# A head-sum table of 64 columns instead of 16 in the attention of a hybrid layer

**Profile.** How to read it: one execution, slowest core, us unless ns; L and a number is a source line. 1 busy time by engine, 2 the same in 40 slices (tenths; PEclk the granted TensorE clock), 3 DMA queues, 4 the chain that set the end, 5 groups by cost and what they waited for, 6 DMA issues and landing times.

```text
span 119.0 us, 2300 instructions; the slowest of 8 cores (116.0 to 119.0 us)
## 1 busy us (share of the span) xinstructions
PE 105.7 (89%) x857; PEld 95.4 (80%) x857; DVE 78.9 (66%) x224; ACT 54.6 (46%) x122; POOL 41.3 (35%) x76
## 2 busy tenths in 40 slices
PE   0077899999997899999995999999999999999991
PEld 0067799999995588989874897989799998798991
DVE  0058488946897994685656778996454834488972
ACT  0170756639999544019415539660261101187500
POOL 6263066899389200095361500220312001202200
PEclk9999999999999999999999999999997559999999
DMA  1883289400000000000000000000000000000001
GB/s 44 100 187 139 57 289 402 179 0 3 3 6 0 0 0 0 6 0 0 0 6 0 0 0 0 6 0 3 0 0 6 0 0 0 0 0 0 6 0 44
DMA packets 2365, 4.41 MB, mean 37 GB/s; under 512 B 537, under 2 KB 1329, under 8 KB 2226
## 3 DMA queue, kind: packets, MB, share of 16 engines
q1 hardware_dynamic: 1616, 3.77, 10.9%
q10 hardware_dynamic: 738, 0.50, 1.4%
HBM read 4.13 MB, written 0.13 MB: 36 GB/s over the span
## 4 chain that ended last, share of the span: by engine, by line
PE 65%; DVE 13%; ACT 8%; DMA 7%; issue 3%; POOL 1%; ACTq 1%; DVEq 0%
PE convB L1168 7%; DMA win_dt<-in_wdt 7%; PE stateEven L1264 6%; PE convA L1168 5%; PE stateOdd L1506 4%; PE stateEven L1256 3%; PE convC L1168 2%; PE turnA L1168 2%; PE small L1506 2%; PE small L1197 2%; PE stateOdd L1256 2%; PE convC L1413 2%; PE stateOdd L1579 2%; PE turnB L1168 2%; PE convA L1283 2%
## 5 line engine op out<-in xcount | busy, mean ns | idle before, releaser
L364 POOL TENSOR_TENSOR lr<-lv,minus_half 128x1 f32<-128x1 f32 (+1 forms) x10 | 7.5, 749 | 20.2 <-DVE lv L974 16.8
L1264 PE MATMUL stateEven<-WxT 128*128 128x256 f32 x73 | 13.4, 338 | 0.0
L1264 PEld LDWEIGHTS stateEven<-WxT 128*128 128x128 f32 x73 | 11.8, 238 | 0.1
L493 POOL TENSOR_SCALAR xc<-xc 128x512 f32<-128x512 f32 x4 | 2.5, 613 | 19.0 <-ACT xc L699 19.0
L770 DVE BATCH_NORM_STATS2 bst<-x 128x6 f32<-128x128 f32 x16 | 3.5, 280 | 7.7 <-DMA x<-in_x 7.7
L1168 PE MATMUL convB<-WxT,hT 128*128 128x256 f32 x48 | 7.0, 290 | 0.4 <-DVE xc L850 0.4
L1047 DVE SCALAR_TENSOR_TENSOR xc<-xc,xs 128x512 f32<-128x512 f32 (+1 forms) x10 | 6.1, 622 | 0.9
L1168 PEld LDWEIGHTS convB<-WxT,hT 128*128 128x128 f32 x48 | 6.1, 189 | 0.8 <-DVE xc L850 0.8
L470 POOL TENSOR_TENSOR M<-M,Sb 128x512 f32<-128x512 f32 x2 | 2.5, 1276 | 11.1 <-DVE M L917 11.1
L1272 PE MATMUL small<-headmean,cols 128*8 128x4 f32 x4 | 0.2, 166 | 6.3 <-DMA cols<-in_cols 6.3
L1256 PE MATMUL stateEven<-xs,h 128*128 128x256 f32 (+1 forms) x16 | 4.9, 398 | 0.5 <-DVE xs L901 0.5
(11 more groups left out here) (336 smaller groups left out, 308.0 us busy)
## 6 DMA issues: line engine op xcount, KB each, us to landing
x<-in_x SPq DMA_DIRECT2D x4, 256.0 KB, 8.1
gu_raw<-in_gu SPq DMA_DIRECT2D x1, 1024.0 KB, 15.3
wzbc<-in_wzbc SPq DMA_DIRECT2D x1, 640.0 KB, 13.2
wdn<-in_dn SPq DMA_DIRECT2D x1, 512.0 KB
attw<-in_att SPq DMA_DIRECT2D x1, 256.0 KB
y<-in_wx ACTq DMA_DIRECT2D x1, 128.0 KB
y<-in_wxt ACTq DMA_DIRECT2D x1, 128.0 KB
conv_bias<-in_bias ACTq DMA_DIRECT2D x1, 128.0 KB
```

Source lines behind the costliest of these rows:

```text
L364: pool.tensor_tensor(dst, src, minus_half[:, 0:n], ALU.pow).then_inc(done[1], 1)
L493: pool.tensor_scalar(up[:, e, :], up[:, e, :], GLU_LIMIT + 1.0, 1.0 - GLU_LIMIT, ALU.min, ALU.max).then_inc(clip_ready, 1)
L1264: pe.matmul(pZ[0][:, 0:rows.shape[1]], weights, rows, start=True, stop=True)
```

**Old kernel.**

| | core 3 | core 0 | core 2 | core 1 |
|---|---|---|---|---|
| span, us | 119.0 | 118.9 | 117.6 | 118.0 |
| mean granted TensorE clock | 0.971 | 0.971 | 0.971 | 0.986 |
| 16 records of L1579 in the chain, us | 2.17 | 2.20 | 2.61 | 1.84 |
| 24 fillers in the chain, us | 5.31 | 5.31 | 5.21 | 4.41 |
| L1586, first tile, in the chain, us | 1.23 | 1.20 | 0.89 | 0.89 |
| start of the last weighting of v (L1150), us | 95.5 | 95.3 | 94.4 | 95.7 |
| end of L1586 in the chain, us | 99.37 | 99.23 | 97.95 | 98.36 |

**Computes.**

```python
q, k, v = split(x @ in_proj_weight.T + in_proj_bias)     # 16 heads of 8
q, k = q / max(|q|, eps), k / max(|k|, eps)               # lengths over the 8 elements of a head
attn = softmax(einsum('nhld,nhmd->nhlm', q, k) * exp(logit_scale))
o = einsum('nhlm,nhmd->nhld', attn, v) * head_scale
x = x + o @ out_w.T + out_b
```

**Patch.**

`headsum` becomes 128 x 64. Its first 16 columns hold the heads, the other 48 come out zero, since no channel falls into them. The GpSimd operations that build it at the start cover 64 columns. Each of the 14 head-sum matmuls moves 64 columns and writes 64 columns of the bank (6 x 64 and 8 x 64 = 512, a full bank). VectorE reads the first 16 of every 64.

```diff
--- before.py
+++ after.py
@@ -28,7 +28,7 @@
 DI, H, DS, TAPS = 256, 8, 64, 4
 HD, KI, NPAIR, PAD = DI // H, DI // P, H * DS // P, TAPS - 1
 E, F = 8, 128
-AH, AD = 16, 8
+AH, AD, HW = 16, 8, 64
 
 
 OWN = S // CORES
@@ -119,7 +119,7 @@
         upto_half = sb("upto_half", [P, P])
         tri = sb("tri", [P, CH])
         headmean = sb("headmean", [P, H // KI])
-        headsum = sb("headsum", [P, AH])
+        headsum = sb("headsum", [P, HW])
         earlier = sb("earlier", [P, E, E])
         ones_r = sb("ones_r", [CH, P], F32R)
         minus_half = sb("minus_half", [P, 128])
@@ -377,8 +377,8 @@
             link(keep(headmean[:, :], ALU.is_ge, 0, [[-HD, H // KI]], 1))
             keep(headmean[:, :], ALU.is_gt, HD, [[HD, H // KI]], -1).then_inc(const_made, 1)
             link(pool.memset(headsum[:, :], 1.0))
-            link(keep(headsum[:, :], ALU.is_ge, 0, [[-AD, AH]], 1))
-            link(keep(headsum[:, :], ALU.is_gt, AD, [[AD, AH]], -1))
+            link(keep(headsum[:, :], ALU.is_ge, 0, [[-AD, HW]], 1))
+            link(keep(headsum[:, :], ALU.is_gt, AD, [[AD, HW]], -1))
             for tap in range(PAD):
                 ins = pool.memset(half_tiles(tap)[:, :, 0:NB, 0:PAD - tap].bitcast(F32), 0.0)
             ins.then_inc(heads_zero, 1)
@@ -1116,7 +1116,8 @@
                     qT[:, t * P:(t + 1) * P].rearrange("p (b l) -> p b l", b=2).unsqueeze(1).to_broadcast([P, NB, 2, CH]),
                     ALU.mult).then_inc(prod_ready, 1)
             dve.wait_ge(head_psum, 1)
-            dve.tensor_scalar(n2c[:, :, :].rearrange("p l h -> p (l h)"), lengths_bank[:, 0:(NOWN + NB) * AH], LEN_SCALE,
+            dve.tensor_scalar(n2c[:, :, :],
+                              lengths_bank[:, 0:(NOWN + NB) * HW].rearrange("p (l w) -> p l w", w=HW)[:, :, 0:AH], LEN_SCALE,
                               L2_FLOOR * LEN_SCALE, ALU.mult, ALU.max).then_inc(n2_ready, 1)
 
             lengths = n2c[:, :, :].rearrange("p l h -> p (l h)")
@@ -1129,7 +1130,7 @@
             dve.scalar_tensor_tensor(rq[:, :, :], rn[:, 0:NOWN, :], LEN_SCALE,
                                      ls[:, 1, :].unsqueeze(1).to_broadcast([P, NOWN, AH]), ALU.mult, ALU.mult)
             dve.wait_ge(head_psum, 2)
-            sd = scores_bank[:, 0:NOWN * NB * AH].rearrange("p (t m h) -> p t m h", t=NOWN, m=NB)
+            sd = scores_bank[:, 0:NOWN * NB * HW].rearrange("p (t m w) -> p t m w", t=NOWN, m=NB)[:, :, :, 0:AH]
             link(dve.tensor_tensor(sc[:, 0, :, :, :], sd,
                                    rn[:, NOWN:, :].unsqueeze(1).to_broadcast([P, NOWN, NB, AH]), ALU.mult))
             link(dve.tensor_tensor(sc[:, 1, :, :, :], sc[:, 0, :, :, :],
@@ -1565,18 +1566,18 @@
             pe.wait_ge(const_made, 2)
             pe.wait_ge(k_ready, 2)
             for m in range(NB):
-                pe.matmul(lengths_bank[:, (NOWN + m) * AH:(NOWN + m + 1) * AH], k2[:, m, :, :].rearrange("p a l -> p (a l)"),
+                pe.matmul(lengths_bank[:, (NOWN + m) * HW:(NOWN + m + 1) * HW], k2[:, m, :, :].rearrange("p a l -> p (a l)"),
                           headsum[:, :], start=True, stop=True)
             pe.wait_ge(k_ready, 3)
             for t in range(NOWN):
-                ins = pe.matmul(lengths_bank[:, t * AH:(t + 1) * AH], q2[:, t * P:(t + 1) * P], headsum[:, :], start=True,
+                ins = pe.matmul(lengths_bank[:, t * HW:(t + 1) * HW], q2[:, t * P:(t + 1) * P], headsum[:, :], start=True,
                                 stop=True)
             ins.then_inc(head_psum, 1)
             for t in range(NOWN):
                 pe.wait_ge(prod_ready, t + 1)
                 for m in range(NB):
-                    at = (t * NB + m) * AH
-                    ins = pe.matmul(scores_bank[:, at:at + AH], prod[:, t, m, :], headsum[:, :], start=True, stop=True)
+                    at = (t * NB + m) * HW
+                    ins = pe.matmul(scores_bank[:, at:at + HW], prod[:, t, m, :], headsum[:, :], start=True, stop=True)
             ins.then_inc(head_psum, 1)
             keep_busy(24, WxT[:, HI, 0, 0:P], WxT[:, HI, 0, :])
```

**After the run.** The edit saved 0.73% of the run time.

The changed kernel takes 119.55 us, median of 20 executions (119.1 to 126.89), against 120.7 us for the kernel before, also 20 (119.5 to 121.81). The ratio is 0.9927, 95% interval 0.9897 to 0.9956: a gain that is real and under 1%. The ratio compares only the executions near the fastest of their kernel and comes to 0.9 us; the medians of all 20 differ by 1.15 us. A second comparison, taken later, gave 119.98 us against 121.31 us, ratio 0.9926 (0.9875 to 0.9976).

What follows compares the result with a forecast made beforehand. TensorE was taken to bound the attention, its fillers slowed by half clock. With the clock held, the sum over keys ends near 97.2 us instead of 99.37; 1.9 us off 120.2 gives 118.3 us, range 117.3 to 119.8.

Steps and rivals of the forecast that it cites:

- what bounded the stage: Attention: TensorE ends last; 24 fillers, 5.31 us at half clock, delay the sum over keys to 97.25 us, VectorE ready at 95.5.
- the wider matmuls are nearly free: Head-sum matmuls: weight load sets the pace, 112 ns a record with 16 columns, 111 ns with 128, so 64 fit beneath.
- the 0.1 us allowed for it: VectorE's read of the head sums: same elements but with a stride, allowed 0.1 us.
- 0.89 us was allowed for it: Sum over keys: its two tiles take 2 x 0.89 us, from near 95.3 us to near 97.2 us.
- the clock holds: Head sums and fillers: 64 columns keep the full clock; scores take 1.8 us instead of 2.17, fillers 2.7 instead of 5.31.
- such stretches half a microsecond: TensorE's new idle stretches in the attention: half a microsecond each, like those at 62 to 66 us, where the clock held.
- its own sum left 95.3 - 94.2 = 1.1 us: Attention: fillers done at 94.2 us; the sum over keys waits for VectorE and begins near 95.3 us.
- the size: Whole kernel: 1.9 us off 120.2, giving 118.3 us; 0.25 chance of faster by over 2%, 0.73 of within 2%.
- The slowest core sets the time, so I take 1.9 us off: Whole kernel: from 2.1 us less on cores 3 and 0, similar on core 2, 1.9 us comes off 120.2.
- 0.8 us was forecast for core 1: Attention's end on core 1: 0.8 us less, against 2.1 us less on cores 3 and 0.
- The rival: Head sums: 64 columns of the 128 that fill the weight load's time are too few; clock falls there, 120.3 us.
- the stretch at 62 to 66 us: Earlier half-microsecond TensorE idles, through which the clock stayed at 1.00; taken as the model for the attention's new idles.

**Why the prediction was partly wrong.**

**Right: what bounded the stage.** The prediction had TensorE as the end of the attention's chain, with 24 fillers at half clock ahead of the sum over keys while VectorE was done. Before, on core 3, the fillers took 5.31 us in the chain and the sum started at 97.05 us, though VectorE had the first operand at 95.5 us. After, the sum waits 0.82 us for VectorE, on core 5.

**Right: the wider matmuls are nearly free.** It reasoned that the weight load sets the pace, since a record took 112 ns with 16 columns and 111 ns with 128. On core 5 with 64 columns the eight records of the keys' lengths take 1.03 us in place of 0.99 and the four of q's 0.46 in place of 0.45. VectorE's strided read takes 0.26 us as before; the 0.1 us allowed for it was not needed. Not foreseen was the first tile of the sum: 0.89 us was allowed for it, and on core 5 it took 1.16 us.

**Right: the clock holds, and that is the main cause of the gain.** The granted clock fell to 0.50 (1.2 GHz) at 91 us on core 3 before, while TensorE's busy share stood at 1.00, and stays at 1.00 (2.4 GHz) on every core through this stage after. With the columns put back to 16 and the wide spacing and strided reads kept, the stage took 12.0 or 13.6 us again in place of 11.6, so it is the columns moved and not the layout. Counted over all executions compared, 46 of 264 cores did not fall with 16 columns, 18 of 64 with 32, and 227 of 232 with 64; the step from 16 to 32 is small, and that to 64 large. With 12 fillers in place of 24 the kernel before became slower (ratio 1.0077): on four cores, where the clock was down through the sum over keys, the stage took 13.3 to 14.1 us with no queue ahead of the sum, so the half clock itself costs. On the three with a mean clock of 0.985 it took 11.6 to 11.7 us, so a short spell costs through the fillers that it slows. The Trainium skill, TensorE: Matmul & The Clock Gate, "What's actually happening", tells of a clock gate with two rates, 1.2 and 2.4 GHz, set by how busy the engine has lately been. The traces agree on both rates (1.00 and 0.50 of 2.4 GHz), but the busy share of the profile did not foretell the fall: on core 3 before it was 1.00 in each of the five microseconds ahead of it. The same page's section "HAM oscillation — how this bites in real kernels" puts falls down to stretches in which TensorE is idle; this fall had no such stretch ahead of it. After the change the clock held through 0.8 us of idle time; the forecast had called such stretches half a microsecond, though its own sum left 95.3 - 94.2 = 1.1 us.

**Right on one core, wrong as a sum: the size.** The forecast was 118.3 us, the time 119.55, within the range of 117.3 to 119.8. For core 3 it had 2.1 us less in the stage, and 13.58 - 11.60 = 1.98 us came. The step that failed is "The slowest core sets the time, so I take 1.9 us off": it passed one core's gain on to the slowest of eight almost whole. The measured gain is 1.15 us by the medians and 0.7% (0.4 to 1.0%) by the ratio. Three things stand in its place:

- The fall is not the same on all cores. In the trace before, four of eight fell for a long spell at half clock and lost 1.97 us; four fell for a short one and lost only 0.41 us (0.8 us was forecast for core 1). In the 33 executions of the kernel before whose cores are listed, 46 of 264 cores did not fall at all, and in 8 no core with the long spell was the slowest.
- The slowest core changes. Cores start the attention up to 3.6 us apart, and when the late fallers are cured, another late core is the slowest. Both together bring 1.97 us on a core down to 1.14 us on the slowest of eight: this is the mean over those 33 executions, when 1.97 or 0.41 us is taken off each core that fell, by its mean clock, and the slowest is named anew. 0.97 us was measured between the mean spans of the slowest core.
- Five executions of 29 still have a core at 0.985 or 0.986, and in each it is the slowest, at 117.8 to 119.0 us (mean 118.6), where the slowest core of the other 24 executions spans 117.8 us on average. Where these five fell wasn't traced; that they make up the missing 0.17 us fits in size and isn't shown.

The three executions that gave 120.2 us also put the start too low: over 20 it is 120.7 us, which makes 0.5 of the 1.25 us by which the forecast of the time is off.

**The rival.** That 64 columns would still be too few, so that the clock falls in the same place and nothing is gained, did not come true: with 64 columns 227 of 232 cores kept the clock. With 32 columns the clock did fall there on seven of the eight cores traced, and 46 of 64 cores show a mean clock below 1.00, but the kernel was faster even so (ratio 0.9903, 0.9864 to 0.9941). Why its ratio is no worse than with 64 columns (0.9927), with so many cores still falling, stays open; only 8 executions stand behind it.

**What to carry to other kernels.**

When the granted clock drops, look at what the matmuls just before it move and not only at whether TensorE is busy: where the weight load sets the pace, more columns cost next to nothing (1.03 us for eight records of 64 columns, 0.99 us for 16), and here they kept the clock. A cure for one core's path is worth, on the slowest of eight, only what is left after its spread over the cores: list spans and clocks of every core over several executions before taking the profiled core's gain for the kernel's.

**What the runs showed of the hardware that was not expected.**

The loss comes in sizes and not in shades. With 16 columns and 24 fillers behind the sums, the stage takes 12.0 or 13.6 us on all 16 cores traced and nothing between, and in the executions compared the mean clock of a core over the whole kernel is about 1.00, 0.985 or 0.971. With 32 columns the stage takes the same 12.0 or 13.6 us on the seven traced cores that fell, and 11.6 us on the one that did not.

A core can fall in another place too. In the kernel with the wide layout and 16 columns moved, core 7 fell at 66 us, long before the head sums, in a stretch in which TensorE waits often for the others:

```profile
65.00:66.00 1.00, 0.44 (x2) 0.20 (x2) 0.66 (x4) 0.86 (x3) 0.00 (x0) 1.00 0.00 0
66.00:67.00 1.00, 0.88 (x4) 0.83 (x4) 0.66 (x5) 0.98 (x2) 0.76 (x2) 0.63 0.00 0
67.00:68.00 1.00, 1.00 (x5) 0.81 (x4) 0.65 (x3) 0.53 (x2) 0.36 (x1) 0.50 0.00 0
68.00:69.00 1.00, 1.00 (x6) 1.00 (x6) 0.58 (x3) 0.00 (x0) 0.56 (x1) 0.50 0.00 0
69.00:70.00 1.00, 1.00 (x8) 1.00 (x8) 0.35 (x1) 0.00 (x0) 0.02 (x1) 0.66 0.00 0
```

From its first weight matmul (9.85 us) to the attention (88.14 us) it needed 78.29 us, where core 7 of the changed kernel needed 86.50 - 9.58 = 76.92: 1.4 us lost. In the attention it then fell for the short spell (12.02 us), and the two falls together show as a mean clock of 0.971, like one long spell. The forecast leaned on the stretch at 62 to 66 us of the kernel before as one through which the clock stays at 1.00; on all 64 cores traced but this one it did.
